# A mixture-of-experts kernel's weight loads, cut from 1152 KB into four pieces of 288 KB, with the order of the work around the first two expert groups changed

## The chip, the cores and the metric

The kernel runs on the eight cores of one Trainium2 chip. Each core has two of the sixteen batches; every core computes with all of the weights, which it loads from device memory itself. The metric is the device time in microseconds (us) of the slowest core, as the median of several runs.

## What is computed

The reference makes tokens from images (a real FFT of 16 x 16 patches, scaled and projected to 192 channels), appends text tokens, applies causal attention, and then a soft mixture of 64 experts with 16 slots each. The change lies in this last part:

```python
logits = jnp.einsum('bmd,npd->bmnp', x, phi_n)
D = jax.nn.softmax(logits, axis=1)
C = jax.nn.softmax(logits.reshape(bsz, m, n * p), axis=-1)
Xs = jnp.einsum('bmd,bmnp->bnpd', x, D)
hdn = _layernorm(Xs, ln_g[:, None, :], ln_b[:, None, :])
hdn = jnp.einsum('bnpd,ndh->bnph', hdn, w1) + b1[:, None, :]
hdn = jax.nn.gelu(hdn, approximate=False)
Ys = jnp.einsum('bnph,nhd->bnpd', hdn, w2) + b2[:, None, :]
Y = jnp.einsum('bsd,bms->bmd', Ys.reshape(bsz, n * p, d), C)
```

Here m is 325 tokens, d is 192, h is 384, n is 64 and p is 16. The weights w1 and w2 are 18.9 MB each in float32, 37.7 MB together.

## The kernel before, in words

Each engine has its own program, written out by hand; the engines meet through semaphores. Patches and attention come first. `dispatch_expert_phase` then makes the logits and both softmaxes, the slots' inputs (`slot_inputs`), their layer norm (`slot_statistics`, `slot_scale`), and their transposes (`slots_T`). A slot transpose belongs to a batch b and a half k of the experts: TensorE transposes into two PSUM banks of a ring of three (`VRING`), VectorE multiplies the result by the layer norm's gain into `xsT` and gives the banks back. `slots_in(i)` adds the bias of the layer norm for the eight experts of pair i, three instructions long; VectorE does it for pair 0, GpSimd for the others.

The experts go through eight groups, called pairs here (`NPAIR`). For pair i, `up(i)` multiplies the slots with w1 (24 matmuls in the program, 48 in the trace), ScalarE applies the gelu, `turn(i, half)` transposes the hidden values, `down(i)` multiplies with w2 (48 in the program, 96 in the trace), ScalarE and VectorE put the result together, and `combine(i)` adds it into the tokens. TensorE's order is up(i+1), turn(i), combine(i-1), down(i), so that it has other work while ScalarE and VectorE handle a pair. `keep_clock` is a run of matmuls on the identity whose result nobody reads.

The weights are 32 loads of 1152 KB, each four experts' w1 or w2: a pair needs two loads of w1 (halves 2i and 2i+1) and two of w2. There are eight buffers for w1 (`RING1`) and seven for w2 (`RING2`), many of them in space that earlier stages have used, so that a load waits for the last reader of that space. SyncE issues all of them, in one order, and each load also waits until the one two before it has landed:

```python
UNDER_WAY = 2

def behind_landed(eng, w, landed, value):
    if len(w.landings) >= UNDER_WAY:
        eng.wait_ge(*w.landings[-UNDER_WAY])
    w.landings.append((landed, value))
```

SyncE's order (lines 1863 to 1899) is: five loads of each kind, w1 half 5, w2 half 5, w1 and w2 half 6 once all slot inputs exist (L1882); then a wait for the last slot transpose (`v_filled`, L1885) and w1 half 7, which lies in space that is read until then; then the loop, where w1 halves 8 and up wait for the up group that has read their buffer (`h_filled`, L1890) and w2 halves 7 and up for the down group (`y_filled`, L1896). TensorE waits at the start of up(i) and down(i) for the two loads' own semaphores. Each of GpSimd's `of_slots` (L1360, a power of -1/2 for the layer norm) waits for VectorE's `svar_ready`.

Of the kernel before, what the change touches and what calls it, by code (L numbers as in the profile page):

```python
# [27 lines left out]
DB = D - P  # L28
# [16 lines left out]
ST = S // P  # L45
# [1192 lines left out]
def dispatch_expert_phase(nc, xsT, hb, phis, gb_in, ident, lg, e1T, xs0, e2s, weights, tokens, ident2, sel, b1f, b2f, b1s, b2s, swap,  # L1238
# [3 lines left out]
    with ExitStack() as ctx:  # L1242
# [76 lines left out]

        S_SLOTS = [L_IN + 2 * QT + 1 + 3 * k for k in range(ST // 2)]  # L1320
        VSTEPS = 10
        V_FIRST_HALF = VN - 2
        assert SN % RING == 2

        def store(eng, sem, b, t):
# [22 lines left out]
        def _(pool):  # L1348
# [4 lines left out]
                pool.wait_ge(var_ready, 1)  # L1353
                pool.tensor_tensor(rstd[:], var[:], half[:, 0:QT], ALU.pow).then_inc(rstd_ready, 1)

            def of_slots(b, u):
                for k in range(2):
                    c = slice(HT_SLOTS * k, HT_SLOTS * k + HT_SLOTS)
                    pool.wait_ge(svar_ready, 2 * b + k + 1)
                    pool.tensor_tensor(srstd[:, c], svar[:, c], half[:, c], ALU.pow).then_inc(srstd_ready, 1)  # L1360
# [13 lines left out]
            of_tokens(1, 1)  # L1374
            expert_constants()
            of_slots(B - 2, 0)
            of_slots(B - 1, 1)
            for i in range(NPAIR):
                if i >= 2:
                    pool.wait_ge(h_filled, i - 1)  # L1380
                if i >= 1:
                    pool.wait_ge(v_freed, VRING + (VN if GE * i >= HALF // 2 else V_FIRST_HALF))
                    slots_in(pool, i)
                if i == 0:
                    pool.memset(ys[:, :, :, D:D + 1], 1.0).then_inc(ones_set, 1)
                if i >= 3:

                    pool.wait_ge(y_filled, i - 2)
                    for k in range(2):
                        select_group(pool, sel, ident2, 2 * i + k).then_inc(sel_ready, 1)  # L1390

        @block.tensor
        def _(pe):
# [120 lines left out]
            def up_bias(i):  # L1514

                if i == 0:
                    pe.wait_ge(split_ready, 4)
                    pe.wait_ge(sel_set, SELS)
                    pe.wait_ge(s_freed, RING + SN - 3)
                for k in range(2):  # L1520
                    bias(hbank[k], b1s, 2 * i + k, HID)
                if i == 0:
                    pe.wait_ge(x_first, 3)
                else:
                    pe.wait_ge(x_ready, 3 * i)
# [16 lines left out]
            def down(i):  # L1542
# [5 lines left out]
                for k in range(2):  # L1548
                    bias(ybank[k], b2s, 2 * i + k, D)
                pe.wait_ge(t_read, 2 * i + 2)  # L1550
                for j in halves_in(i):
                    pe.wait_ge(weights.w2_in[j % RING2], 16 * (j // RING2 + 1))
                for t in range(HT2):
                    for e in range(GE):
                        w = weights.w2s[(2 * i + e // 2) % RING2]
# [46 lines left out]
            slots_T(0, 0)  # L1602
            slot_inputs(1, [2, 3], e1_half)
            assert s.n == SN
            slots_T(0, 1)
            slots_T(1, 0)
            keep_clock(pe, mbank, ident, 8)
            up(0, (0, 1, 2))
            for i in range(NPAIR):
                if i + 1 < NPAIR:  # L1610
                    up(i + 1, (0, 1, 2))
                if i == 0:
                    slots_T(1, 1)
                turn(i, 0)
                if i >= 1:
                    combine(i - 1, (0,))
                turn(i, 1)
                if i >= 1:
                    combine(i - 1, (1, 2))
                down(i)  # L1620
# [102 lines left out]
        def _(dve):  # L1723
# [108 lines left out]
            slot_statistics(1, 0, last_slots)  # L1832
            slots_T(0, 0)
            slot_scale(1, 1, 0)
            slots_T(0, 1)
            slots_T(1, 0)
            dve.wait_ge(v_freed, VRING + V_FIRST_HALF)
            slots_in(dve, 0)
            slot_statistics(1, 1, last_slots)
            slot_scale(1, 1, 1)  # L1840
            slots_T(1, 1)
# [22 lines left out]
        def _(sp):  # L1864
# [17 lines left out]
            sp.wait_ge(s_filled, SN)  # L1882
            load_w1(sp, weights, EARLY + 2)
            load_w2(sp, weights, EARLY + 2)
            sp.wait_ge(v_filled, VN)  # L1885
            sp.wait_ge(shifted, B * ST)
            load_w1(sp, weights, RING1 - 1)
            for i in range(NPAIR):

                sp.wait_ge(h_filled, i + 1)  # L1890
                for j in halves_in(i):
                    if j + RING1 < HALVES:
                        load_w1(sp, weights, j + RING1)

                if i >= 1:
                    sp.wait_ge(y_filled, i)  # L1896
                    for j in halves_in(i - 1):
                        if j + RING2 < HALVES:
                            load_w2(sp, weights, j + RING2)
            for t in range(QT):  # L1900
                store(sp, stored, 0, t)

# [26 lines left out]
class Weights:  # L1929
# [6 lines left out]
    def __init__(self, nc, ctx, w1, w2, phi_space, lg0_space, late_space):  # L1936
        self.w1, self.w2 = (x.rearrange("n a b -> (n a b)").rearrange("(j e r f) -> j r e f", e=2, r=P, f=WROW)
                            for x in (w1, w2))
        a = Alloc(nc, ctx, "wt")
        self.landings = []  # L1940
        self.w1_in = [a.sem(f"w1_in{j}") for j in range(RING1)]
        self.w2_in = [a.sem(f"w2_in{j}") for j in range(RING2)]
        self.w1s = [a.sb(f"w1{j}", [P, 2, WROW])[:] for j in range(EARLY)]
        self.w2s = [a.sb(f"w2{j}", [P, 2, WROW])[:] for j in range(EARLY)]

# [22 lines left out]
UNDER_WAY = 2


def behind_landed(eng, w, landed, value):

    if len(w.landings) >= UNDER_WAY:
        eng.wait_ge(*w.landings[-UNDER_WAY])
    w.landings.append((landed, value))


def load_w1(eng, w, j):

    behind_landed(eng, w, w.w1_in[j % RING1], 16 * (j // RING1 + 1))  # L1980
    eng.dma_start(w.w1s[j % RING1], w.w1[j]).then_inc(w.w1_in[j % RING1], 16)


def load_w2(eng, w, j):

    behind_landed(eng, w, w.w2_in[j % RING2], 16 * (j // RING2 + 1))
    eng.dma_start(w.w2s[j % RING2], w.w2[j]).then_inc(w.w2_in[j % RING2], 16)
# [112 lines left out]
```

## Time and profile before

| What | Value |
|---|---|
| Time before, median of 3 runs | 290.83 us (289.7 to 291.14) |
| The profiled execution | 289.62 us |
| Its span, slowest core (core 7) | 288.0 us |
| Spans of the eight cores | 281.9 to 288.0 us |
| Mean granted clock of TensorE, core 7 | 0.973 |
| TensorE matmuls, busy | 253.5 us (88%) |
| VectorE, ScalarE, GpSimd, busy | 133.3, 102.2 and 51.6 us |
| Read from device memory | 41.8 MB |

The profile is that of one execution on its slowest core, and its times start with the first instruction, so the span is shorter than the execution's time by what lies around the program. The first weight load is issued at 139.04 us; the first up group starts at 192.47 us and the last down group at 277.47 us. "issue" in the profile's rows is time in which an engine stood still and no semaphore explains it. The granted clock is given as a share: 1.00 is the upper of TensorE's two levels (2.4 GHz) and 0.50 the lower (1.2 GHz).

### The profile page before, as it was taken

The page shows a single profiled execution, that of the slowest core. Times are in us where ns is not written, and L with a number is a line of the kernel's source. Part 1 is how long each engine was busy: PE and PEld are TensorE (multiplying, and loading weights), DVE is VectorE, ACT ScalarE, POOL GpSimd, SP SyncE. Part 2 cuts the span into 40 slices and gives each one's busy share as a digit, 9 for nine tenths or more (in the row PEclk, how much of TensorE's full clock was granted, in tenths as well). Part 3 has the DMA queues.
Part 4 walks back from the last instruction along what each step waited for, and adds up shares of the span by engine and source line. Part 5 has one row for each costly group of instructions (what it writes and reads, how often), then busy time and mean ns, then how long its engine had stood idle before and what let it go on. Part 6 is the DMA issues. An engine that isn't in the chain of part 4 may idle for free.

```text
span 288.0 us, 7071 instructions; the slowest of 8 cores (281.9 to 288.0 us)
## 1 busy us (share of the span) xinstructions
PE 253.5 (88%) x2683; PEld 191.4 (66%) x2683; DVE 133.3 (46%) x345; ACT 102.2 (35%) x224; POOL 51.6 (18%) x95
## 2 busy tenths in 40 slices
PE   7998989999989888899899899986787996959963
PEld 3587967868657677557886798962553662827752
DVE  6338426678596673225672478772310120102123
ACT  2313067641675606733256576341110110101110
POOL 6101100000118661000420002106320230200000
PEclk9999999999999999999999999997998899779998
DMA  6594012000000000000589999672799799999502
GB/s 118 69 180 117 1 26 59 0 0 2 2 2 0 3 0 2 0 2 1 183 300 318 307 314 328 224 258 73 265 304 318 270 327 306 309 360 332 179 2 71
DMA packets 14226, 42.75 MB, mean 148 GB/s; under 512 B 1301, under 2 KB 5930, under 8 KB 14194
## 3 DMA queue, kind: packets, MB, share of 16 engines
q1 hardware_dynamic: 13564, 41.90, 46.0%
q10 hardware_dynamic: 630, 0.40, 0.7%
q8 instruction: 22, 0.36, 0.5%
q14 instruction: 10, 0.08, 0.1%
HBM read 41.80 MB, written 0.50 MB: 147 GB/s over the span
## 4 chain that ended last, share of the span: by engine, by line
PE 38%; issue 6%; DVE 5%; ACT 1%; POOL 1%; DVEq 0%; ACTq 0%; POOLq 0%
PE di_mbank L1508 6%; PE di_sbank L1558 6%; PE di_sbank L1474 6%; PE di_vbank L1574 5%; PE di_sbank L1539 3%; PE di_sbank L532 3%; PE di_sbank L1460 2%; PE di_sbank L1958 1%; DVE all_lg L1845 1%; PE di_sbank L1422 1%; PE di_vbank L1487 1%; PE di_sbank L1508 1%; PE di_sbank L1492 1%; PE di_mbank L1492 1%; DVE di_nms L1774 1%
## 5 line engine op out<-in xcount | busy, mean ns | idle before, releaser
L1102 DVE TENSOR_REDUCE at_mx<-at_vbank 128x1 f32<-128x326 f32 (+2 forms) x44 | 22.3, 554 | 8.5 <-PE at_vbank L724 8.5
L1845 DVE COPY all_lg<-di_sbank 128x384 f32<-128x384 f32 x16 | 8.9, 556 | 33.2 <-PE di_sbank L1539 33.2
L1574 PE MATMUL di_vbank<-ys,e2s 128*128 128x193 f32 (+1 forms) x96 | 19.8, 347 | 2.7 <-DVE ys L1849 2.7
L1711 ACT COPY ys<-di_sbank 128x192 f32<-128x192 f32 x16 | 4.3, 324 | 43.2 <-PE di_sbank L1558 43.2
L1849 DVE COPY_PREDICATED ys<-all_second,di_sbank 128x192 f32<-128x192 int32 x16 | 5.1, 371 | 30.9 <-ACT ys L1711 30.9
L1574 PEld LDWEIGHTS di_vbank<-ys,e2s 128*128 128x128 f32 (+1 forms) x96 | 15.9, 190 | 4.0 <-issue 3.4
L958 ACT CAST at_qT<-at_sbank 128x384 fp32r<-128x384 f32 x24 | 10.5, 493 | 17.0 <-PE at_sbank L687 17.0
L1703 ACT ACTIVATE hid<-di_mbank 128x384 f32<-128x384 f32 x8 | 3.9, 491 | 35.1 <-PE di_sbank L1508 35.1
L1539 PEld LDWEIGHTS di_sbank<-all_ident,hid 128*128 128x128 f32 x48 | 8.0, 228 | 9.9 <-issue 9.6
L1558 PE MATMUL di_sbank<-wt_w,all_lg 64*32 64x192 f32 x480 | 13.2, 325 | 0.8 <-DVE all_lg L1845 0.8
L1539 PE MATMUL di_sbank<-all_ident,hid 128*128 128x128 f32 x48 | 10.7, 331 | 3.1 <-DVE all_lg L1845 1.7
L1508 PE MATMUL di_sbank<-wt_w,di_xr 64*32 64x384 f32 x96 | 11.0, 560 | 2.5 <-issue 2.5
L687 PE MATMUL at_sbank<-attn_identr,attn_stk 128*128 128x128 f32 x108 | 12.6, 255 | 0.1
L1508 PE MATMUL di_mbank<-wt_w,xsT 64*32 64x384 f32 x96 | 11.0, 560 | 1.7 <-POOL xsT L1344 1.2
L386 PEld LDWEIGHTS pt_bank<-pt_wemb,pt_img 112*128 112x128 f32 (+1 forms) x64 | 12.3, 254 | 0.2
L386 PE MATMUL pt_bank<-pt_wemb,pt_img 112*128 112x192 f32 (+1 forms) x64 | 12.5, 353 | 0.0
L1360 POOL TENSOR_TENSOR di_srstd<-di_svar,di_half 128x4 f32<-128x4 f32 x4 | 4.1, 1028 | 44.9 <-DVE di_svar L1791 44.9
L966 ACT ACTIVATE at_probs<-at_sbank 128x396 f32<-128x396 f32 x24 | 10.2, 508 | 4.7 <-PE at_sbank L757 4.7
L1774 DVE TENSOR_REDUCE di_nms<-di_sbank 128x1 f32<-128x325 f32 x16 | 7.8, 489 | 8.6 <-PE di_sbank L1422 8.5
L1644 ACT ACTIVATE late<-di_sbank,di_nms 128x325 f32<-128x325 f32 x16 | 8.5, 533 | 8.8 <-DVE e2s L1777 8.8
L687 PEld LDWEIGHTS at_sbank<-attn_identr,attn_stk 128*128 128x128 f32 x108 | 10.5, 140 | 1.6 <-issue 1.0
L677 PE MATMUL at_sbank<-attn_wa,all_ident 128*128 128x192 f32 x58 | 11.0, 334 | 0.3 <-ACT at_qT L958 0.3
(299 smaller groups left out, 635.7 us busy)
## 6 DMA issues: line engine op xcount, KB each, us to landing
wt_w<-in_L_ffn_w_dram SPq DMA_DIRECT2D x18, 1152.0 KB, 7.4
late<-in_L_ffn_w_dram SPq DMA_DIRECT2D x6, 1152.0 KB, 7.3
after_phi<-in_L_ffn_w_dram SPq DMA_DIRECT2D x4, 1152.0 KB, 7.2
all_lg<-in_L_ffn_w_dram SPq DMA_DIRECT2D x2, 1152.0 KB, 7.7
w1last<-in_L_ffn_w_dram SPq DMA_DIRECT2D x2, 1152.0 KB, 6.3
pt_img<-in_x_dram SPq DMA_DIRECT2D x6, 196.0 KB, 6.8
phi_in<-in_L_ffn_phi_dram SPq DMA_DIRECT2D x1, 768.0 KB, 7.4
pt_pw_a<-in_L_tok_proj_w_dram SPq DMA_DIRECT2D x1, 216.0 KB, 2.9
```

The costliest lines, as they stand in the source:

```text
L386: mm = pe.matmul(bank[u * 2 + t][0:r, 0:D], px, wemb[:, p, :], start=(p == 0), stop=(p == PWS - 1))
L677: pe.matmul(o[:, 0:D], ident[:], wa[:, 0, :], start=True, stop=True)
L687: mm = pe.transpose(o[:, t * P:t * P + P].bitcast(F32R), stk[u][:, t, first + 2 * p:first + 2 * p + 2, :].bitcast(F32R), identr[:].bitcast ...
L958: act.copy(dst[:, p, :].bitcast(F32R), o[:, 0:LP].bitcast(F32R)).then_inc(s_freed, 1)
L1102: dve.tensor_reduce(mx[u][:, t, h0:h0 + 2 * n - 1:2], o[:, 0:n * keys].rearrange("p (n k) -> p n k", n=n), AX.X, ALU.max).then_inc(v_freed, 1)
L1474: mm = pe.matmul(o[:, j * (D + 1):(j + 1) * (D + 1)], lg[u][0:r, t, st * P:st * P + P], xn[u][0:r, t, :], start=(t == 0), stop=(t == QT - 1))
L1508: mm = pe.matmul(hbank[k][EC * e:EC * e + EC, 0:HID], xsT[r, t, GE * i + e, 0:EC] if k == 0 else xr[i % 2][r, t, e, :], w[r, e % 2, HID * ...
L1539: mm = pe.transpose(tbank[:, t * P:t * P + P], hid[i % 2][:, :, DT * half + t:HID:HT2], ident[:])
L1558: mm = pe.matmul(ybank[k][EC * e:EC * e + EC, 0:D], hT[r, t, EC * e:EC * e + EC], w[r, e % 2, D * t:D * t + D], start=False, stop=(t == HT ...
L1574: mm = pe.matmul(cbank[t][0:r, b * (D + 1):(b + 1) * (D + 1)], e2s[b][:, i, t * P:t * P + r], ys[:, b, i % YS, :], start=(i == 0 and b == ...
L1774: dve.tensor_reduce(nms[u][:, n:n + 1], o[:, 0:L], AX.X, ALU.max, negate=True)
L1845: dve.tensor_copy(hT[:, DT * half:DT * half + DT, :], tbank[:, 0:HID].rearrange("p (t c) -> p t c", t=DT)).then_inc(t_read, 1)
```

## The change

It has two parts. The first is in the weight loads. Each of the 32 loads becomes four DMAs of 64 partitions and one of the load's two rows (288 KB, contiguous in device memory), and each waits until the DMA four before it has landed. The semaphore of every load is replaced by one, `landed`, that SyncE itself raises when it has waited for the last quarter of a load, which happens as it issues the last quarter of the load after; `last_landed` does this for the end of the list. TensorE waits for a count, the place of the load in the list `LOADS`. The second part is in the order. SyncE waits for `v_filled` and loads w1 half 7 after halves 8 and 9 and no longer before. TensorE and VectorE handle the transposes of the experts' first half for both batches first (`slots_T(1, 0)` ahead of `slots_T(0, 1)`), `V_FIRST_HALF` falls accordingly, VectorE's `slots_in(0)` moves ahead of its `slots_T(0, 1)`, GpSimd's `slots_in(1)` ahead of its last power instruction, and TensorE runs six `keep_clock` matmuls between up(0) and up(1).

```diff
-        V_FIRST_HALF = VN - 2
+        V_FIRST_HALF = VN - 4
...
             of_slots(B - 2, 0)
-            of_slots(B - 1, 1)
+            of_slots(B - 1, 1, (0,))
+            pool.wait_ge(v_freed, VRING + V_FIRST_HALF)
+            slots_in(pool, 1)
+            of_slots(B - 1, 1, (1,))
...
-                for j in halves_in(i):
-                    pe.wait_ge(weights.w1_in[j % RING1], 16 * (j // RING1 + 1))
+                pe.wait_ge(weights.landed, in_order(1, halves_in(i)))
...
+            slots_T(1, 0)
             slots_T(0, 1)
-            slots_T(1, 0)
             keep_clock(pe, mbank, ident, 8)
             up(0, (0, 1, 2))
+            pe.wait_ge(s_freed, RING + SN - 2)
+            keep_clock(pe, tbank, ident, 6)
...
             slot_scale(1, 1, 0)
-            slots_T(0, 1)
             slots_T(1, 0)
             dve.wait_ge(v_freed, VRING + V_FIRST_HALF)
             slots_in(dve, 0)
+            slots_T(0, 1)
...
-            sp.wait_ge(v_filled, VN)
-            sp.wait_ge(shifted, B * ST)
-            load_w1(sp, weights, RING1 - 1)
             for i in range(NPAIR):
...
+                if i == 0:
+                    sp.wait_ge(v_filled, VN)
+                    sp.wait_ge(shifted, B * ST)
+                    load_w1(sp, weights, RING1 - 1)
...
+            last_landed(sp, weights)
...
+PARTS = 4
+LOADS = [(k, j) for j in range(EARLY + 1) for k in (1, 2)] \
+    + [(k, j) for j in range(EARLY + 1, EARLY + 3) for k in (1, 2)] \
+    + [(1, j) for j in (8, 9, 7, 10, 11)] + [(2, 7), (2, 8), (1, 12), (1, 13), (2, 9), (2, 10), (1, 14), (1, 15)] \
+    + [(2, j) for j in range(11, HALVES)]
...
+def load(eng, w, k, j):
+
+    assert LOADS[w.started // PARTS] == (k, j)
+    dst, src = (w.w1s[j % RING1], w.w1[j]) if k == 1 else (w.w2s[j % RING2], w.w2[j])
+    for q in range(PARTS):
+        behind_landed(eng, w)
+        r = slice(DB * (q % 2), DB * (q % 2) + DB)
+        eng.dma_start(dst[r, q // 2, :], src[r, q // 2, :]).then_inc(w.part_in[w.started % (2 * PARTS)], 16)
+        w.started += 1
...
+def behind_landed(eng, w):
+
+    n = w.started - PARTS
+    if n >= 0:
+        eng.wait_ge(w.part_in[n % (2 * PARTS)], 16 * (n // (2 * PARTS) + 1))
+        if n % PARTS == PARTS - 1:
+            eng.sem_inc(w.landed, 1)
```

The rows below are each engine's instructions in program order, with line, operation, output, inputs and shape; `late`, `wt_w`, `w1last` are weight buffers, and in brackets stand the semaphores waited for. First TensorE, from the end of up(0) to the start of up(1), before:

```order
L1508 MATMUL di_mbank<-wt_w,xsT 32x384
L1508 MATMUL di_sbank<-wt_w,di_xr 32x384
L1492 MATMUL di_mbank<-all_b1s,sel 128x384 [waits di_h_used]
L1492 MATMUL di_sbank<-all_b1s,sel 128x384
L1508 MATMUL di_mbank<-wt_w,xsT 32x384 [waits di_x_ready,wt_w1_in2,wt_w1_in3]
```

and now:

```order
L1510 MATMUL di_mbank<-wt_w,xsT 32x384
L1510 MATMUL di_sbank<-wt_w,di_xr 32x384
L1963 MATMUL di_sbank<-all_ident 128x128 [waits di_s_freed]
L1963 MATMUL di_sbank<-all_ident 128x128 x5
L1494 MATMUL di_mbank<-all_b1s,sel 128x384 [waits di_h_used]
L1494 MATMUL di_sbank<-all_b1s,sel 128x384
L1510 MATMUL di_mbank<-wt_w,xsT 32x384 [waits di_x_ready,wt_landed]
```

Six identity matmuls stand ahead of the bias matmuls that wait for the gelu of pair 0, and the two load semaphores have become one count. Next GpSimd, around its first `slots_in`, before:

```order
L1360 TENSOR_TENSOR di_srstd<-di_svar,di_half 128x4 [waits di_svar_ready] x4
L1385 MEMSET ys 128x8
L1341 TENSOR_TENSOR di_xr<-xsT 128x12x16 [waits di_v_freed]
L1341 TENSOR_TENSOR di_xr<-xsT 128x12x16
L1344 TENSOR_TENSOR xsT<-xsT 128x3x4x32 [waits di_x_ready]
```

and now:

```order
L1360 TENSOR_TENSOR di_srstd<-di_svar,di_half 128x4 [waits di_svar_ready] x3
L1341 TENSOR_TENSOR di_xr<-xsT 128x12x16 [waits di_v_freed]
L1341 TENSOR_TENSOR di_xr<-xsT 128x12x16
L1344 TENSOR_TENSOR xsT<-xsT 128x3x4x32 [waits di_x_ready]
L1360 TENSOR_TENSOR di_srstd<-di_svar,di_half 128x4 [waits di_svar_ready]
```

`slots_in(1)` has moved ahead of the fourth power instruction, which waits for VectorE's last slot statistics. Last SyncE, from w1 half 6 on, before:

```order
L1981 DMA late<-in_L_ffn_w_dram 128x2x1152 [waits di_s_filled,wt_w1_in5]
L1987 DMA late<-in_L_ffn_w_dram 128x2x1152 [waits wt_w2_in5]
L1981 DMA w1last<-in_L_ffn_w_dram 128x2x1152 [waits di_v_filled,di_shifted,wt_w1_in6]
L1981 DMA wt_w<-in_L_ffn_w_dram 128x2x1152 [waits di_h_filled,wt_w2_in6]
L1981 DMA wt_w<-in_L_ffn_w_dram 128x2x1152 [waits wt_w1_in7]
```

and now, with most quarters left out:

```order
L1992 DMA late<-in_L_ffn_w_dram 64x1152 [waits di_s_filled,wt_part_in4]
...
L1992 DMA wt_w<-in_L_ffn_w_dram 64x1152 [waits di_h_filled,wt_part_in4]
L1992 DMA wt_w<-in_L_ffn_w_dram 64x1152 [waits wt_part_in5]
...
L1992 DMA w1last<-in_L_ffn_w_dram 64x1152 [waits di_v_filled,di_shifted,wt_part_in4]
...
L1992 DMA wt_w<-in_L_ffn_w_dram 64x1152 [waits di_h_filled,wt_part_in0]
```

The wait for the last slot transpose stands behind the two loads that need only up(0) to have finished, and no longer ahead of them.

## Rows read from the trace of the kernel before

**Rows 1.** Order of time, SyncE: start us, us, what; of the first fourteen loads.

```profile
139.04 0.40 SPq L1981 DMA_DIRECT2D wt_w<-in_L_ffn_w_dram  x1
...
145.87 0.37 SPq L1981 DMA_DIRECT2D wt_w<-in_L_ffn_w_dram  x1
...
175.29 0.37 SPq L1981 DMA_DIRECT2D all_lg<-in_L_ffn_w_dram  x1
...
188.05 0.37 SPq L1981 DMA_DIRECT2D late<-in_L_ffn_w_dram  x1
```

**Rows 2.** The same view, the eighteen loads after (x4, x2: merged).

```profile
202.40 0.37 SPq L1981 DMA_DIRECT2D w1last<-in_L_ffn_w_dram  x1
202.91 12.32 SPq L1981 DMA_DIRECT2D wt_w<-in_L_ffn_w_dram  x4
...
261.27 3.82 SPq L1987 DMA_DIRECT2D wt_w<-in_L_ffn_w_dram  x2
```

**Rows 3.** Who waited for whom, SyncE: us in total, times, longest us.

```profile
SPq L1885 <- PE di_vbank L1487: 13.3, 1, 13.3
```

**Rows 4.** Stretches: us, busy PE PEld DVE ACT POOL, PEclk, DMA share, GB/s.

```profile
205.42:215.35 9.93, 8.49 (x174) 6.08 (x181) 1.76 (x4) 1.42 (x4) 2.35 (x5) 1.00 0.99 345
215.35:228.09 12.74, 10.55 (x174) 6.47 (x181) 1.75 (x4) 1.42 (x4) 2.35 (x5) 0.87 0.96 338
228.09:236.47 8.38, 8.23 (x174) 5.86 (x182) 1.76 (x4) 1.41 (x4) 2.35 (x5) 1.00 0.76 266
236.47:249.53 13.06, 10.50 (x174) 7.20 (x173) 1.76 (x4) 1.41 (x4) 2.35 (x5) 0.87 0.96 298
249.53:262.61 13.08, 9.93 (x175) 6.54 (x180) 1.75 (x4) 1.42 (x4) 0.53 (x2) 0.87 0.99 330
262.61:270.93 8.32, 8.17 (x175) 5.80 (x180) 1.76 (x4) 1.42 (x4) 0.00 (x0) 1.00 0.93 324
...
277.47:288.00 10.53, 4.31 (x108) 3.50 (x108) 3.18 (x11) 0.54 (x2) 0.00 (x0) 0.91 0.16 50
```

**Rows 5.** Who waited for whom, TensorE, 200 to 282 us.

```profile
PE di_mbank L1508 <- issue: 5.0, 2, 3.0
...
PE di_sbank L1508 <- issue: 2.5, 1, 2.5
...
PE di_sbank L1539 <- issue: 1.4, 1, 1.4
```

**Rows 6.** The same view, 50 to 138 us: its longest row.

```profile
PE at_sbank L763 <- ACT at_probs L966: 2.7, 6, 0.6
```

**Rows 7.** The page: TensorE busy us and instructions; DMA share in 40 slices; queue q8.

```profile
PE 253.5 (88%) x2683; PEld 191.4 (66%) x2683; DVE 133.3 (46%) x345; ACT 102.2 (35%) x224; POOL 51.6 (18%) x95
...
DMA  6594012000000000000589999672799799999502
...
q8 instruction: 22, 0.36, 0.5%
```

**Rows 8.** Order of time, TensorE, around up(0), up(1); [idle before, releaser].

```profile
189.66 1.95 PE L1958 MATMUL di_mbank<-all_ident 128*128 128x128 f32 x16
...
195.81 0.41 PE L1492 MATMUL di_mbank<-all_b1s,sel 128*128 128x384 f32 x1 [1.17 <-ACT hid L1703]
...
197.59 0.82 PE L1508 MATMUL di_mbank<-wt_w,xsT 64*32 64x384 f32 x1 [1.20 <-POOL xsT L1344]
...
201.25 0.96 PE L1487 MATMUL di_vbank<-all_ident,di_xsn 128*128 128x128 f32 x6
```

**Rows 9.** Order of time, GpSimd: the first slots_in(1) instructions.

```profile
195.13 1.01 POOL L1341 TENSOR_TENSOR di_xr<-xsT 128x192 f32<-128x192 f32 x2
```

**Rows 10.** Stretches as in rows 4: small rows arriving early, and after an issue at 188.05.

```profile
17.00:17.50 0.50, 0.50 (x10) 0.15 (x4) 0.00 (x0) 0.00 (x0) 0.00 (x0) 1.00 1.01 336
18.50:19.30 0.80, 0.80 (x7) 0.50 (x5) 0.00 (x0) 0.00 (x0) 0.00 (x0) 1.00 1.08 146
188.00:189.00 1.00, 0.29 (x3) 0.13 (x2) 0.94 (x2) 1.00 (x2) 0.00 (x0) 1.00 0.02 8
```

More of the change, by code:

```diff
@@ L1354, in of_tokens, with of_slots @@
                 pool.tensor_tensor(rstd[:], var[:], half[:, 0:QT], ALU.pow).then_inc(rstd_ready, 1)
-            def of_slots(b, u):
-                for k in range(2):
+            def of_slots(b, u, halves=(0, 1)):
+                for k in halves:
                     c = slice(HT_SLOTS * k, HT_SLOTS * k + HT_SLOTS)
@@ L1380, in _ @@
                     pool.wait_ge(h_filled, i - 1)
-                if i >= 1:
                     pool.wait_ge(v_freed, VRING + (VN if GE * i >= HALF // 2 else V_FIRST_HALF))
@@ L1550, in down @@
                 pe.wait_ge(t_read, 2 * i + 2)
-                for j in halves_in(i):
-                    pe.wait_ge(weights.w2_in[j % RING2], 16 * (j // RING2 + 1))
+                pe.wait_ge(weights.landed, in_order(2, halves_in(i)))
                 for t in range(HT2):
@@ L1939, in __init__ @@
         a = Alloc(nc, ctx, "wt")
-        self.landings = []
-        self.w1_in = [a.sem(f"w1_in{j}") for j in range(RING1)]
-        self.w2_in = [a.sem(f"w2_in{j}") for j in range(RING2)]
+        self.started = 0
+        self.part_in = [a.sem(f"part_in{q}") for q in range(2 * PARTS)]
+        self.landed = a.sem("landed")
         self.w1s = [a.sb(f"w1{j}", [P, 2, WROW])[:] for j in range(EARLY)]
@@ L1965, in select_group, with in_order, last_landed @@
                            ident2[:, n:n + PAIR_E - 1:2].unsqueeze(2).to_broadcast([P, GE, EC]))
[L1968 to L1975, printed above, removed]
+PARTS = 4
[3 more added lines that the diff above has]
+    + [(2, j) for j in range(11, HALVES)]
+def in_order(k, js):
+    return max(LOADS.index((k, j)) for j in js if j < HALVES) + 1
+def load(eng, w, k, j):
[12 more added lines that the diff above has]
+            eng.sem_inc(w.landed, 1)
+def last_landed(eng, w):
+    for _ in range(PARTS):
+        behind_landed(eng, w)
+        w.started += 1
 def load_w1(eng, w, j):
-    behind_landed(eng, w, w.w1_in[j % RING1], 16 * (j // RING1 + 1))
-    eng.dma_start(w.w1s[j % RING1], w.w1[j]).then_inc(w.w1_in[j % RING1], 16)
+    load(eng, w, 1, j)
 def load_w2(eng, w, j):
-    behind_landed(eng, w, w.w2_in[j % RING2], 16 * (j // RING2 + 1))
-    eng.dma_start(w.w2s[j % RING2], w.w2[j]).then_inc(w.w2_in[j % RING2], 16)
+    load(eng, w, 2, j)
 def fusion_kernel(nc, i, out):
```

## The prediction

> **What bounds the kernel now.** I read the loads first, then the experts' stretches, then the waits. SyncE issues fourteen loads between 139.04 and some 188.5 us [rows 1], and the other eighteen from 202.40 to 264.72 us (the second of the last pair: 261.27 + 3.82 - 0.37) [rows 2]. In between it stands 13.3 us at L1885, where it waits for the last slot transpose, which is in TensorE's order behind up(1) [rows 3]. From 202.91 on the sixteen intervals between issues have a mean of (264.72 - 202.91) / 16 = 3.86 us, and in the first stage the eight loads from 145.87 to 175.29 us took 3.68 us each [rows 1, 2]. With a load of 1152 KB (1.18 MB) this is 306 and 321 GB/s, while the DMA engines are 0.93 to 0.99 busy in most of the experts' stretches [rows 4]. So the loads are a chain of their own, near its limit while it runs, that stands still for a while before 202 us.
>
> TensorE is the other chain. The six stretches from one down group to the next do the same work, yet they take 9.93, 12.74, 8.38, 13.06, 13.08 and 8.32 us [rows 4]. The two clean ones have a granted clock of 1.00 (2.4 GHz); the three longest have 0.87, a part of them at the lower level (1.2 GHz). What the long ones hold are stops in the midst of matmuls that no semaphore explains: 5.0 us in two, 2.5 and 1.4 us [rows 5]. In 50 to 138 us the longest row of such waits is one for ScalarE, 0.6 us at most at a time [rows 6], and the DMA engines stand idle there [rows 7]. Queue q8 moved 22 packets of 0.36 MB together, 16 KB each, and TensorE ran 2 x 2683 = 5366 matmuls and weight loads [rows 7], that is 244 instructions a packet. I take q8 for TensorE's instruction stream, and the stops for its packets coming late behind weight loads; that is an inference, since no row names it.
>
> **What the change does, part by part.**
>
> *The first two groups.* up(1) waits today until 197.59 us for GpSimd's `slots_in(1)` [rows 8], which begins only at 195.13 us, behind the fourth power instruction [rows 9]. After the change it needs nothing later than the first half's transposes, so it is done well before. Its bias matmuls start at 195.81 us, after a gap of 1.17 us for the gelu [rows 8]; six identity matmuls fill that gap: eight cost 1.95 us [rows 8], so six 1.5 us, which is 0.3 us more than the gap. up(1) now takes from 197.59 to the transposes at 201.25 us [rows 8], 3.7 us, with single matmuls of 0.82 us; the granted clock fell after the two gaps in front of it. At the upper level it would take half, 1.85 us, from 195.81 + 0.6 + 0.3 = 196.7 to 198.6 us. That is 2.7 us earlier. The earlier `slots_in(0)` may give up(0) a few tenths more; I count nothing. VectorE's delayed `slots_T(0, 1)` is needed first by a late pair, so it is covered.
>
> *The stops.* If the instruction packets come in time, the stretches fall to the clean ones' mean of 8.35 us: 9.93 + 12.74 + 13.06 + 13.08 - 4 x 8.35 = 15.4 us [rows 4]. With four quarters, 1152 KB at most lie ahead of a packet where 2304 KB do now. TensorE alone would then start the last down group at 277.47 - 2.7 - 15.4 = 259.4 us.
>
> *The loads.* What is late next is the last load. After the change w1 halves 8 and 9 wait only for up(0), which ends at 195.81 - 1.17 = 194.64 us [rows 8], when the fourteenth load is still coming in; the wait for the last transpose stands behind those two loads, some 8 us of stream, and will have been met. So the stream has no standstill left but the gates of the first stage. The first data came 1.0 us after an issue (8 GB/s in the first us, [rows 10]), so the stream starts at 140.0 us, and with u us for each load the last has landed at 140.0 + 32 u.
>
> What is u? Today a whole load is left under way when SyncE sees one landed, 3.86 us of stream. After the change three quarters are left, 2.9 us, against 1.0 us to the first data and some 0.4 us to issue. SyncE itself needs 4 x 0.4 = 1.6 us a load, since an issue takes 0.37 us [rows 1], which the stream covers. So on the average the stream doesn't run dry, but it has less room for a DMA engine that lags. I take 4.0 us, 0.14 us above the present pace, because this is nearest to the same bytes in the same rows. The lower bound is 3.68 us [rows 1]. The upper one comes from the nearest transfers to fewer partitions and with short rows: 146 GB/s in 18.50 to 19.30 us, or 8.1 us a load; but the images, which go to 48 partitions, moved at 336 GB/s in 17.00 to 17.50 us [rows 10], so partitions alone need not slow it.
>
> Counting by SyncE costs nothing that I can find: a load counts when the next load's last quarter is issued, and wherever SyncE stops at a gate, the load before that gate is needed only some groups later. The last load counts after down(6), which is ahead of down(7) in any case.
>
> *The sum.* With u = 4.0 the last load lands at 268.0 us, later than TensorE's 259.4 us: the last down group waits for it. From its start to the end are 10.53 us now [rows 4]. TensorE will have stood still before it, so I add 1.6 us for matmuls at the lower level, about what up(1) loses today (3.7 - 1.85 = 1.85 us), a little less as much of the tail lies on other engines. The span is 268.0 + 10.5 + 1.6 = 280.1 us against 288.0 us. The profiled execution took 289.62 us, 1.62 more than its span, and the median of the runs, 290.83 us, is 1.21 us above that. So 281.7 us for such an execution and **282.9 us** for the median.
>
> **Rivals.**
>
> *The stream slows down (slower).* Place: each quarter's landing, which alone lets the fourth one after it be issued. Smaller DMAs, and half the partitions in each, could make u larger. All 32 loads are on the path, so each 0.1 us of u costs 3.2 us, and the gain is gone at u = (288.0 - 12.1 - 140.0) / 32 = 4.25 us, that is 278 GB/s. At 4.4 us the time is 295.7 us, at 5.0 us 314.9 us. For it speaks that the stream's present pace is near its limit with twice the bytes under way, and that it falls to 146 GB/s with short rows; against it the 336 GB/s to 48 partitions [rows 10]. The Trainium skill states such a mechanism (SBUF — State Buffer, "Door 1: The DMA port swizzle" and "Can I just issue two DMAs to hit both halves?"): 64 partitions reach half the ports, 196 GB/s measured, and two such DMAs in different halves don't add up. An estimate by that page's 196 GB/s is 6.0 us a load and some 347 us; the 336 GB/s don't agree with it, though only half a microsecond long. A chance of 0.24 for slower than 292.3 us this way, about 0.15 of it above 298 us.
>
> *The stops stay.* If what delays a packet of instructions is not the bytes under way, the stretches remain, the loads are in time, and only the first groups gain: 290.83 - 2.7 = 288.1 us. For it: stretches with a DMA share of 0.99 are both long and short of stops (9.93 and 13.08 us, [rows 4]), so load on the DMA engines alone doesn't decide. Against: no such stop without loads [rows 6, 7]. The Trainium skill says that a DMA engine takes turns between its queues after each whole packet (DMA: Bandwidth & Descriptors, "Queues, rings and completion order"); if a packet did not shrink with the load, this rival would hold. A chance of 0.09.
>
> *The pace meets the break-even* (u of 4.20 to 4.29 us): no difference, 0.07. *Faster than the range*, both chains without the costs that I added: 0.02.
>
> **How the numbers follow.** My forecast, u from 3.68 to 4.20 us, has 0.58: 140 + 32 x 3.68 + 12.1 + 2.8 = 272.7 us at the one end, though the gates of the first stage keep it from that (the thirteenth load is not issued before some 188 us [rows 1]; 188 + 1.0 + 20 x 3.68 + 12.1 + 2.8 = 277.5 us, and without the 1.6 us 275.9 us), and 289.3 us at the other. The range is 275 to 298 us: it takes in the forecast, the stops that stay, the break-even and the slow stream up to u = 4.47 us, and leaves out the slow stream beyond (0.15) and the 0.02. Half a per cent of 290.83 us is 1.45 us, about what a measurement can tell from no change: faster is below 289.4 us, slower above 292.3 us. Faster: 0.58, 0.07 of the stops' 0.09, and 0.02, together 0.67. Same: 0.07 and 0.02, 0.09. Slower: 0.24.
>
> **What would show it.** In the changed kernel's profile the issues should run on without the 13.3 us wait, four to a load, a load each 4.0 us; the last quarter should land at some 268 us and the last down group start then. up(1) should end near 198.6 us at a granted clock of 1.00, and the stretches in the middle should take about 8.4 us, the later ones longer and ended by waits for loads, no longer by "issue" in the midst of matmuls. The prediction is wrong in its price if the loads pace off 4.25 us or more, and wrong in its mechanism if the stops are there as before, or if the last down group starts long after the last landing.

## The result: 326.66 us, 12% slower, and the profile after

| What | Before | After |
|---|---|---|
| Median of the runs | 290.99 us (289.7 to 291.47) | 326.66 us (325.02 to 338.17) |
| Ratio, 95% interval | 1 | 1.1215 [1.1154, 1.1276] |
| The profiled execution | 289.62 us | 326.45 us |
| Its span, slowest core | 288.0 us (core 7) | 324.9 us (core 2) |
| Mean granted clock, that core | 0.973 | 0.924 |

In some executions, that of 338.17 us among them, the cores of a die have a lower granted clock and the time is some per cent longer, and the ratios, like the times of the experiments below, are of the other executions.

The page of the changed kernel first: TensorE's busy time, the DMA engines' share and rate in 40 slices, the chain that ended last, and the weight quarters with their median time from issue to landing.

```profile
PE 257.6 (79%) x2692; PEld 194.5 (60%) x2695; DVE 134.0 (41%) x345; ACT 102.2 (31%) x224; POOL 52.2 (16%) x95
...
DMA  6690030000000000079999999999999999999801
GB/s 123 94 205 9 0 74 2 0 2 2 2 3 0 2 0 2 1 168 220 230 223 232 227 228 216 227 229 233 234 221 217 228 222 231 218 236 212 203 28 62
...
DMA 51%; PE 2%; issue 2%; SPq 1%; DVE 1%; ACT 0%; DVEq 0%; ACTq 0%
...
wt_w<-in_L_ffn_w_dram SPq DMA_DIRECT2D x72, 288.0 KB, 5.0
```

TensorE's work is what it was, 257.6 us against 253.5 us [rows 7], but the chain that ended last is now made of loads (51% of the span). The DMA engines are 0.9 busy or more in each full slice of the loads, yet they move some 225 GB/s there, where shares of 0.93 to 0.99 meant 298 to 345 GB/s before [rows 4]. Stretches of the same kernel say it more exactly (columns as in rows 4; the first row is for later).

```profile
17.00:17.50 0.50, 0.34 (x7) 0.18 (x3) 0.11 (x1) 0.00 (x0) 0.00 (x0) 1.00 1.13 179
140.00:188.00 48.00, 45.87 (x313) 40.78 (x312) 30.04 (x91) 27.26 (x58) 7.91 (x14) 1.00 0.96 224
190.00:240.00 50.00, 31.48 (x556) 21.01 (x558) 11.49 (x30) 5.26 (x14) 11.44 (x21) 0.83 0.96 226
240.00:300.00 60.00, 35.79 (x600) 23.94 (x584) 7.02 (x16) 5.65 (x16) 5.25 (x12) 0.83 0.96 225
311.00:324.90 13.90, 8.04 (x108) 6.09 (x108) 3.37 (x11) 0.54 (x2) 0.00 (x0) 0.62 0.12 38
```

A share of 0.96 at 224 to 226 GB/s is the thing to see: the engines are not idle, each byte takes them longer. SyncE's order of time shows how even the stream is (start, us, what, merged):

```profile
139.01 40.10 SPq L1992 DMA_DIRECT2D wt_w<-in_L_ffn_w_dram  x32
...
211.88 9.35 SPq L1992 DMA_DIRECT2D wt_w<-in_L_ffn_w_dram  x8
221.99 4.37 SPq L1992 DMA_DIRECT2D w1last<-in_L_ffn_w_dram  x4
...
296.19 11.25 SPq L1992 DMA_DIRECT2D wt_w<-in_L_ffn_w_dram  x8
```

From the fifteenth load at 211.88 to the thirty-first at 296.19 us lie 16 loads, (296.19 - 211.88) / 16 = 5.27 us each; the wait of 13.3 us [rows 3] is gone, and w1 half 7 (`w1last`) goes out at 221.99 us behind the two loads it was moved behind. Next, who waited for whom on TensorE, 200 to 320 us:

```profile
PE di_sbank L1558 <- SPq L2002: 27.8, 5, 11.3
PE di_mbank L1510 <- SPq L2002: 15.9, 1, 15.9
...
PE di_mbank L1510 <- issue: 0.6, 2, 0.5
```

The five and the one waits for SyncE's count of landed loads are 27.8 + 15.9 = 43.7 us. The stops without a semaphore, 8.9 us before [rows 5], are 0.6 us. Around up(1), TensorE's order of time reads:

```profile
194.39 1.60 PE L1963 MATMUL di_sbank<-all_ident 128*128 128x128 f32 x12
195.75 0.42 PE L1494 MATMUL di_mbank<-all_b1s,sel 128*128 128x384 f32 x1
...
198.38 0.95 PE L1489 MATMUL di_vbank<-all_ident,di_xsn 128*128 128x128 f32 x6
```

The six identity matmuls (12 in the trace) took 1.60 us, and up(1) gave way to the transposes at 198.38 us, where 201.25 us stood before [rows 8]. And the last down group, in the same view further on:

```profile
310.97 4.33 PE L1558 MATMUL di_sbank<-wt_w,all_lg 64*32 64x192 f32 x96 [4.34 <-SPq L2002]
```

It starts at 310.97 us, on a load, where 277.47 us began the tail of before [rows 4].

### The profile page after: what moved, and what is told of

Read it like the earlier page. It is cut to its first block, busy times and chain, and to the rows that moved or that the text cites. A ratio compares the mean times of both kernels' runs of the same rounds, so it can differ in the third digit from the quotient of the medians.

```text
span 324.9 us, 7303 instructions; the slowest of 8 cores (319.3 to 324.9 us)
## 1 busy us (share of the span) xinstructions
PE 257.6 (79%) x2692; PEld 194.5 (60%) x2695; DVE 134.0 (41%) x345; ACT 102.2 (31%) x224; POOL 52.2 (16%) x95
## 4 chain that ended last, share of the span: by engine, by line
DMA 51%; PE 2%; issue 2%; SPq 1%; DVE 1%; ACT 0%; DVEq 0%; ACTq 0%
DMA wt_w<-in_L_ffn_w_dram 29%; DMA late<-in_L_ffn_w_dram 10%; DMA after_phi<-in_L_ffn_w_dram 6%; DMA all_lg<-in_L_ffn_w_dram 4%; DMA w1last<-in_L_ffn_w_dram 3%; PE di_sbank L1558 1%; PE di_vbank L1574 1%; SPq L1992 1%; DVE all_h L1862 0%; DVE ys L1851 0%; ACT ys L1713 0%; SPq L2002 0%; SPq L2000 0%; DVE di_rec L1857 0%; DVEq L1242 0%
## 5 line engine op out<-in xcount | busy, mean ns | idle before, releaser
L1558 PE MATMUL di_sbank<-wt_w,all_lg 64*32 64x192 f32 x480 | 19.1, 421 | 27.2 <-SPq L2002 26.4
L1558 PEld LDWEIGHTS di_sbank<-wt_w,all_lg 64*32 64x32 f32 x480 | 13.3, 136 | 30.4 <-issue 28.1
L1510 PE MATMUL di_mbank<-late,xsT 64*32 64x384 f32 x24 | 6.1, 654 | 15.9 <-SPq L2002 15.9
L958 ACT CAST at_qT<-at_sbank 128x384 fp32r<-128x384 f32 x24 | 10.5, 492 | 17.1 <-PE at_sbank L687 17.1
L1510 PEld LDWEIGHTS di_mbank<-late,xsT 64*32 64x32 f32 x24 | 1.7, 134 | 18.6 <-issue 18.6
L1341 POOL TENSOR_TENSOR di_xr<-xsT 128x192 f32<-128x192 f32 x14 | 7.3, 545 | 33.7 <-PE di_sbank L1510 30.1
L1540 PE MATMUL di_sbank<-all_ident,hid 128*128 128x128 f32 x48 | 10.3, 324 | 2.0 <-DVE all_lg L1847 2.0
## 6 DMA issues: line engine op xcount, KB each, us to landing
wt_w<-in_L_ffn_w_dram SPq DMA_DIRECT2D x72, 288.0 KB, 5.0
late<-in_L_ffn_w_dram SPq DMA_DIRECT2D x24, 288.0 KB, 5.1
after_phi<-in_L_ffn_w_dram SPq DMA_DIRECT2D x16, 288.0 KB, 4.8
all_lg<-in_L_ffn_w_dram SPq DMA_DIRECT2D x8, 288.0 KB, 5.7
w1last<-in_L_ffn_w_dram SPq DMA_DIRECT2D x8, 288.0 KB, 5.0
```

The source lines that it names most:

```text
L958: act.copy(dst[:, p, :].bitcast(F32R), o[:, 0:LP].bitcast(F32R)).then_inc(s_freed, 1)
L1510: mm = pe.matmul(hbank[k][EC * e:EC * e + EC, 0:HID], xsT[r, t, GE * i + e, 0:EC] if k == 0 else xr[i % 2][r, t, e, :], w[r, e % 2, HID * ...
L1540: mm = pe.transpose(tbank[:, t * P:t * P + P], hid[i % 2][:, :, DT * half + t:HID:HT2], ident[:])
L1558: mm = pe.matmul(ybank[k][EC * e:EC * e + EC, 0:D], hT[r, t, EC * e:EC * e + EC], w[r, e % 2, D * t:D * t + D], start=False, stop=(t == HT ...
```

## The experiments

Each kernel ran beside the kernel before on the same chip, and its ratio is against the executions of before that went with it. "Under way" is what may be issued and not yet landed; "left" what is still under way when SyncE sees one piece landed. The pace is the time from the first issue of the fifteenth load to that of the last, over 17, on the slowest core and as the mean of the eight (before, where the fifteenth comes out of a standstill, it is taken from the sixteenth, over 16). "Engine time a row" is worked out from the stretch 215 to 255 us of each trace's slowest core: DMA share x 16 engines x 4608 bytes / rate (before, with 0.92 and 306 GB/s: 222 ns). In the diffs `...` stands for lines left out, and the `.then_inc(...)` that ends each `dma_start` line is left off.

| Kernel | One DMA | Under way, left (KB) | Pace, us a load: slowest core, mean | Engine time a row, ns | Time, us | Ratio |
|---|---|---|---|---|---|---|
| before | whole load | 2304, 1152 | 3.86, 3.93 | 222 | 290.99 | 1 |
| after | 64 adjoining partitions | 1152, 864 | 5.22, 5.21 | 313 | 326.45 | 1.1215 |
| e3_eight_under_way | 64 adjoining | 2304, 2016 | 4.66, 4.19 | 300 | 305.24 | 1.0490 |
| e1_spread | every second partition | 1152, 864 | 4.67, 4.58 | 236 | 302.58 | 1.0402 |
| e2_columns | 128 partitions, half a row | 1152, 864 | 4.54, 4.50 | 242 | 301.25 | 1.0377 |
| e5_spread_eight | every second | 2304, 2016 | 3.61, 3.61 | 229 | 288.71 | 0.9910 |
| e9_spread_six | every second | 1728, 1440 | 3.91, 3.83 | 230 | 283.38 | 0.9715 |
| e7_rows_two | 128 partitions, one row | 1152, 576 | 5.10, 5.07 | 237 | 319.13 | 1.0996 |
| e6_rows_three | 128 partitions, one row | 1728, 1152 | 4.16, 4.02 | 228 | 287.46 | 0.9883 |
| e4_whole_loads | whole load | 2304, 1152 | 3.79, 3.78 | 222 | 283.98 | 0.9757 |

**Which partitions a quarter goes to.** e1_spread changes one line of the kernel after, so that a quarter goes to every second partition:

```diff
-        r = slice(DB * (q % 2), DB * (q % 2) + DB)
+        r = slice(q % 2, P, 2)
```

> The changed kernel, but each quarter takes every second partition (0, 2, 4, ... or 1, 3, 5, ...) and no longer partitions 0 to 63 or 64 to 127. Same bytes, same number of DMAs, same four under way, same rows of 4608 B. Theory 1 (pieces of one half of the partitions make the DMA engines share half of the ways into the on-chip memory): a load takes 3.7 to 4.1 us, rows of 4608 B take some 180 to 230 ns on the average and no longer 309 ns, the time is 275 to 287 us. Theory 2 (1152 KB under way are too few) and theory 3 (a DMA of 288 KB has a fixed price): unchanged, 5.2 us a load, 323 to 330 us.

It took 302.58 us, ratio 1.0402 [1.0330, 1.0474], between what theory 1 and the other two had said. The stretch from 215 to 255 us of the kernel after, and then of this one:

```profile
215.00:255.00 40.00, 22.84 (x390) 14.36 (x390) 4.71 (x11) 3.95 (x12) 6.26 (x15) 0.79 0.96 226
```

```profile
215.00:255.00 40.00, 30.62 (x516) 19.84 (x522) 5.68 (x14) 4.63 (x14) 7.45 (x17) 0.83 0.83 259
```

The rate rises from 226 to 259 GB/s while the share falls from 0.96 to 0.83: a row now costs an engine 236 ns instead of 313, but the engines stand still for a sixth of the time. So there are two costs. e2_columns gives each quarter all 128 partitions, half a row each:

```diff
-        r = slice(DB * (q % 2), DB * (q % 2) + DB)
+        c = slice(WROW // 2 * (q % 2), WROW // 2 * (q % 2) + WROW // 2)
-        eng.dma_start(dst[r, q // 2, :], src[r, q // 2, :])
+        eng.dma_start(dst[:, q // 2, c], src[:, q // 2, c])
```

> The changed kernel, but each quarter is half of a row of all 128 partitions (128 x 2304 B, still 288 KB, four under way). Theory 1: all partitions are reached, so 3.7 to 4.3 us a load (rows half as long may cost a little) and 275 to 293 us. Theories 2 and 3: 5.2 us a load or more, 323 us or more.

301.25 us, 1.0377 [1.0256, 1.0499], the same as e1_spread within the intervals: the shorter rows of 2304 bytes cost nothing to speak of, and 64 partitions are as good as 128 if they lie spread out.

**Writing or reading.** Adjoining partitions of a quarter are also adjoining rows in device memory. e12_half_on_chip writes to 64 adjoining partitions what it reads from every second row; e13_half_in_memory does the reverse.

```diff
+        v = slice(q % 2, P, 2)
-        eng.dma_start(dst[r, q // 2, :], src[r, q // 2, :])
+        eng.dma_start(dst[r, q // 2, :], src[v, q // 2, :])
```

```diff
+        v = slice(q % 2, P, 2)
-        eng.dma_start(dst[r, q // 2, :], src[r, q // 2, :])
+        eng.dma_start(dst[v, q // 2, :], src[r, q // 2, :])
```

> The changed kernel (quarters, four under way), with each quarter read from every second row of the load in device memory and written to partitions 0 to 63 or 64 to 127. Rows of the weights so come to other partitions than their own; the amount of work is the same. If the half of the partitions that is written is what slows the rows: 5.1 to 5.3 us a load, as the change, 323 to 330 us. If the 288 KB in one piece of device memory are: 4.5 to 4.8 us a load, as the spread quarters, 299 to 306 us.

> The reverse: each quarter is read from 288 KB in one piece of device memory and written to every second partition. Rows of the weights so come to other partitions than their own; the amount of work is the same. If the half of the partitions is what slows the rows: 4.5 to 4.8 us a load, 299 to 306 us. If the one piece of device memory is: 5.1 to 5.3 us a load, 323 to 330 us.

e12 took 324.73 us, 1.1186 [1.1002, 1.1369], e13 302.61 us, 1.0424 [1.0264, 1.0584]. Their stretches from 215 to 255 us, e12 first:

```profile
215.00:255.00 40.00, 23.50 (x397) 15.56 (x398) 5.06 (x12) 3.70 (x10) 6.52 (x13) 0.83 0.94 223
```

```profile
215.00:255.00 40.00, 26.42 (x448) 17.80 (x456) 4.63 (x10) 3.70 (x10) 6.52 (x13) 0.83 0.80 247
```

e12 is the kernel after over again (0.94 busy at 223 GB/s, 311 ns a row), e13 is e1_spread (0.80 at 247 GB/s, 239 ns). The dear rows come from writing to 64 adjoining partitions, and not from reading.

**How much is under way.** e3_eight_under_way keeps the adjoining partitions and lets eight quarters be under way; a number `UNDER` takes the place of `PARTS` in the waits and the semaphores.

```diff
+UNDER = 8
...
-    n = w.started - PARTS
+    n = w.started - UNDER
```

> The changed kernel with eight quarters under way, 2304 KB as before the change. Theory 1: unchanged, 5.2 us a load, 322 to 329 us, and a quarter takes some 10 us to land and no longer 5. Theory 2: the pace of before, 3.7 to 4.0 us a load, 278 to 288 us. Theory 3: unchanged or, if only the landing is dear, as theory 2.

305.24 us, 1.0490 [1.0392, 1.0588]. The same stretch, first on the slowest core and then on the fastest:

```profile
215.00:255.00 40.00, 31.38 (x504) 20.71 (x503) 5.82 (x13) 4.24 (x12) 7.05 (x15) 0.84 1.03 253
```

```profile
215.00:255.00 40.00, 31.45 (x596) 20.47 (x588) 5.90 (x14) 4.78 (x14) 7.58 (x17) 0.93 1.03 318
```

The share is 1.03 on every core, as full as it gets, yet the rates lie anywhere from 253 to 318 GB/s (mean 290) and the paces from 3.82 to 4.66 us a load (mean 4.19): with the same bytes under way as before, the partitions alone have a price that differs from core to core, and 4.66 us is the dearest core. e5_spread_eight joins both edits (the line of e1_spread and `UNDER = 8`).

> Quarters of every second partition, eight under way (2304 KB). If the two prices found so far (half of the partitions; only 1152 KB under way) are all there is, both are gone: 3.6 to 3.9 us a load, TensorE's stops are back (7 to 11 us of issue waits in matmuls of the experts), 281 to 288 us, as the whole loads in the new order. If each DMA of 288 KB has a price of its own (four times as many landings), 4.2 us a load or more and 293 us or more.

288.71 us, 0.9910 [0.9865, 0.9956], with the best pace of all, 3.61 us a load:

```profile
215.00:255.00 40.00, 33.42 (x638) 21.35 (x645) 5.90 (x14) 4.79 (x14) 7.57 (x17) 0.91 1.00 322
```

So quarters as such cost the stream nothing, and each of the two costs is there alone. In means of the eight cores, the partitions alone add 0.58 us to 3.61 us (4.19), the fewer bytes under way 0.97 us (4.58), and both together 1.60 us (5.21): they add up. The time of e5_spread_eight is all the same 4.7 us above that of the whole loads of e4_whole_loads below, with as many bytes under way; TensorE's stops are 8.6 us in it and 3.3 us in e4 (means of the eight cores), for a reason that stays open. e7_rows_two asks for the bytes alone: halves of a load, one of its two rows for all partitions, two under way.

```diff
-PARTS = 4
+PARTS = 2
+UNDER = 2
...
-        eng.dma_start(dst[r, q // 2, :], src[r, q // 2, :])
+        eng.dma_start(dst[:, q, :], src[:, q, :])
```

> New order, pieces of one row of all 128 partitions (576 KB), two under way: 1152 KB as in the quarters. Depth theory: the pace of the spread quarters, 4.4 to 4.8 us a load or worse, since after a landing one piece is left and no longer three; 300 to 312 us, stops of 1 us or less. If the number of DMAs were what costs: 3.9 to 4.1 us a load, 283 to 290 us.

319.13 us, 1.0996 [1.0939, 1.1053], with all partitions in every DMA, and slower still than the 300 to 312 us expected. The stretch, and TensorE's waits from 196 to 320 us:

```profile
215.00:255.00 40.00, 25.51 (x403) 16.28 (x402) 5.27 (x12) 4.24 (x12) 7.05 (x15) 0.82 0.76 236
```

```profile
PE di_sbank L1558 <- SPq L2002: 27.3, 4, 10.6
PE di_mbank L1510 <- SPq L2002: 9.9, 1, 9.9
...
PE di_sbank L1558 <- issue: 1.5, 1, 1.5
```

A quarter of the engines' time is idle, and only 576 KB are left when a piece has landed. e6_rows_three has `UNDER = 3`:

> New order, each load in two pieces of one row of all 128 partitions (576 KB), three under way (1728 KB). Depth theory: between the paces at 1152 and 2304 KB, 3.8 to 4.1 us a load, and between their stops, 2 to 5 us of them; 278 to 290 us. If the depth must be 2304 KB for the full pace, 4.2 us or more and 293 us or more.

287.46 us, 0.9883 [0.9853, 0.9913], at 4.16 us a load. Pieces to all or to every second partition pace at 5.10 us (576 KB left), 4.67 and 4.54 us (864 left) with 1152 KB under way, at 4.16 us (1152 left) and 3.91 us (1440 left) with 1728 KB, and at 3.79 us (1152 left) and 3.61 us (2016 left) with 2304 KB. More bytes under way make the stream faster, and so, with as many under way, do smaller pieces, which leave more.

**The order.** e4_whole_loads keeps the new order and the counting and takes whole loads, two under way:

```diff
-PARTS = 4
+PARTS = 1
+UNDER = 2
...
-        eng.dma_start(dst[r, q // 2, :], src[r, q // 2, :])
+        eng.dma_start(dst, src)
```

> The changed order alone: whole loads of 1152 KB, two under way, counted by SyncE, everything else as after the change. All theories: 3.7 to 3.9 us a load, no standstill of 13 us, up(1) ends near 198.6 us. If the stops of TensorE come from the bytes under way (my theory of them), they stay and the time is 286 to 290 us; if they don't, 278 to 284 us.

283.98 us, 0.9757 [0.9680, 0.9834]. SyncE's order of time, from the end of up(0) on, and TensorE's stops:

```profile
196.17 4.18 SPq L1992 DMA_DIRECT2D wt_w<-in_L_ffn_w_dram  x2
202.81 0.37 SPq L1992 DMA_DIRECT2D w1last<-in_L_ffn_w_dram  x1
208.17 11.76 SPq L1992 DMA_DIRECT2D wt_w<-in_L_ffn_w_dram  x4
```

```profile
PE di_mbank L1510 <- issue: 3.9, 2, 2.2
PE di_sbank L1558 <- issue: 3.8, 2, 2.8
```

w1 halves 8 and 9 go out at 196.17 us, `w1last` at 202.81: the stream no longer stands still. The stops are 7.7 us on this core, the slowest, and 3.3 us in the mean of the eight; before, that mean was 8.1 us. The bytes under way are those of before, so my theory of the stops, which put this kernel at 286 to 290 us, missed. e8_old_order is the reverse, the quarters of the kernel after in the order of before (all order edits of the diff undone).

> The quarters as in the change (64 partitions, four under way), with the order of before the change. The stream of 5.2 us a load is the only chain: its first fourteen loads end behind the last slot transpose, so the wait of 13.3 us is gone in any case, and the order gives nothing: 324 to 330 us. If the order's 7 us add to it: 331 to 336 us.

326.26 us, 1.1217 [1.1153, 1.1281], the same as with the new order. Under the slow stream the order is worth nothing.

e10_moves_only is e4_whole_loads with w1 half 7 back at its place of before, as the diff shows; e11_loads_only is the other part of the order alone, w1 half 7 behind halves 8 and 9, with all other work as it was ordered before.

```diff
+            sp.wait_ge(v_filled, VN)
+            sp.wait_ge(shifted, B * ST)
+            load_w1(sp, weights, RING1 - 1)
             for i in range(NPAIR):
...
-                if i == 0:
-                    sp.wait_ge(v_filled, VN)
-                    sp.wait_ge(shifted, B * ST)
-                    load_w1(sp, weights, RING1 - 1)
```

> Whole loads of 1152 KB, two under way, w1 half 7 ahead of halves 8 and 9 behind the last slot transpose, as before the change; all other moves of the change (transposes, slots_in, six identity matmuls). Theory: up(1) ends 2.7 us earlier and the stops stay; the last transpose comes earlier too, so the standstill shrinks from 13.3 to some 10.5 us. 287 to 289.5 us. If the early groups don't reach the end: 290 to 292 us.

> Whole loads of 1152 KB, two under way, w1 half 7 behind halves 8 and 9, all else in the order of before. The standstill of 13.3 us is nearly gone, the last load lands some 5 us earlier than before; since TensorE, with its stops, sets the end, that should give 0 to 3 us: 287 to 291 us. If loads were what held TensorE back in the long stretches, 283 to 286 us.

e10 took 287.30 us, 0.9837 [0.9790, 0.9884], e11 284.82 us, 0.9754 [0.9703, 0.9804]: moving one load brought as much as the whole new order, and more than the 0 to 3 us that I had expected of it. In e10 SyncE still waits for the last slot transpose (us in total, times, longest):

```profile
SPq L1887 <- PE di_vbank L1489: 10.7, 1, 10.7
```

Both kernels also count landed loads. e14_count_only therefore keeps the counting, with whole loads, and moves nothing.

> The kernel before with whole loads, two under way, in the order of before everywhere; only the counting of landed loads by SyncE and TensorE's wait for a count are taken over. The theory puts the gain of 2.5 per cent that moving one load brought down to the place of the load: then this kernel, which moves nothing, takes 290 to 292 us, with the wait of some 13 us for the last slot transpose still there and stops of TensorE of 8 to 10 us in the experts. The rival says that part of that gain came from the counting, which changes when TensorE's instructions for the waits are fetched and when it sees a load: then 286 to 289 us.

289.61 us, 0.9940 [0.9887, 0.9993], with the wait as it was:

```profile
SPq L1883 <- PE di_vbank L1487: 13.2, 1, 13.2
```

The counting brings some 0.6% (0.1 to 1.1%); the rest of e11's 2.5% is the place of the load. The stops of TensorE, mean of the eight cores, fall with it: 8.1 us before, 7.1 in e14, 5.5 in e11, 5.4 in e10, 3.3 in e4. In e14 they are short where waits for loads are long: the four cores on which TensorE waited 2.1 to 5.3 us for a load have stops of 3.7 to 5.5 us, the four that waited 0.2 us at most have 9.1 to 10.3 us.

**The best of both.** e9_spread_six takes the new order, every second partition, and six quarters under way (`UNDER = 6`).

> New order, quarters of every second partition, six under way (1728 KB). By the paces at four (4.67 us) and eight (3.61 us) 3.8 to 4.2 us a load, by the stops at 1152 and 2304 KB 3 to 6 us of issue waits in the experts' matmuls; 281 to 289 us. It beats the whole loads in the new order (283.98 us) only if the pace is 3.8 us or less.

283.38 us, 0.9715 [0.9663, 0.9766], the fastest measured, though its interval and that of e4_whole_loads overlap. Its stretch from 215 to 255 us, its waits on TensorE, and for comparison the stops of e5_spread_eight:

```profile
215.00:255.00 40.00, 34.39 (x601) 22.95 (x608) 7.03 (x16) 5.66 (x16) 7.59 (x17) 0.96 0.98 314
```

```profile
PE di_sbank L1558 <- issue: 3.5, 2, 1.8
...
PE di_sbank L1558 <- SPq L2003: 1.9, 2, 1.1
PE di_mbank L1510 <- issue: 1.4, 2, 0.7
```

```profile
PE di_sbank L1558 <- issue: 4.5, 2, 2.8
PE di_mbank L1510 <- issue: 4.2, 2, 2.6
```

Its stream is slower than that of e5_spread_eight (3.91 against 3.61 us a load), and it is 5.3 us faster: the stops are 3.5 + 1.4 = 4.9 us against 4.5 + 4.2 = 8.7 us (means of the eight cores: 4.4 and 8.6 us). In e9 the last load and TensorE come to the last down group together (269.85 and 270.05 us), in e5 the loads are done ten microseconds before it (264.60 and 274.10 us).

## Why the prediction was wrong

**The price of a load failed.** "I take 4.0 us, 0.14 us above the present pace" stands against 5.22 us, past the break-even of 4.25 us. By the prediction's own sum, 140 + 32 x 5.22 + 12.1 + 2.8 gives 321.9 us; the measured 326.66 us are 4.8 us more: the last down group starts at 310.97 us and not at 307.0 us (+4.0), the tail takes 324.9 - 311.0 = 13.9 us and not 12.1 us (+1.8; clock 0.62, last row of the stretches), and the median lies 1.8 and not 2.8 us above the span (-1.0). The mechanism of the rival that was given 0.24 is what happened, and two arguments kept it there.

*The 336 GB/s.* I set "the 336 GB/s to 48 partitions" against a price for 64 partitions. That row is half a microsecond of one core [rows 10]. In the same half microsecond of the same execution the other seven cores moved 89 to 158 GB/s, and the kernel after, with the same images, shows 179 GB/s (first row of the stretches above). Three microseconds around it, on the core of the row, show:

```profile
15.50:18.50 3.00, 3.00 (x41) 2.05 (x36) 1.11 (x2) 0.00 (x0) 0.00 (x0) 1.00 0.94 161
```

161 GB/s, at a share of 0.94. The row was the peak of a transfer and no pace, and spoke against nothing. The whole transfer can't be called proof for the rival either, since its rows have 896 bytes and each of its DMAs goes to 16 partitions, so that short rows may be what slows it. The Trainium skill (SBUF — State Buffer, "Door 1: The DMA port swizzle") states that partitions 0 to 63 reach half of the ports, with some 218 GB/s as a ceiling; that would be a reason why a row to adjoining partitions takes longer. The 223 to 226 GB/s at four quarters under way agree within 4%; the 253 to 318 GB/s of e3_eight_under_way are above what one half would allow, so two halves under way together do add up, on some cores a good deal. That every second partition goes at the full rate (e5, 322 GB/s) agrees with the same rule, since these reach all ports. The runs show which partitions are dear to write; that the ports are the reason is the page's account and was not tested by itself.

*The reserve.* "Three quarters are left, 2.9 us, against 1.0 us to the first data and some 0.4 us to issue" held that 1152 KB are enough. They are not: with pieces to all or to every second partition, the pace was 4.54 to 4.67 us with 1152 KB under way in quarters and 5.10 us in halves of a load, and it took 2304 KB to come to 3.61 and 3.79 us. A mean of stream time over a mean delay missed that a quarter counts as landed only when its slowest row has; in the trace's records of e1_spread from 215 to 255 us, half of the rows take 178 ns and one in twenty over 600 ns. That these late rows are what drains the stream is my reading; no run took them away.

**What held.** The order did what its steps said: up(1) ended at 198.38 us (198.6 forecast), the wait of 13.3 us went, and whole loads in the new order took 283.98 us, near the forecast of 282.9 us, but by luck, since the path is another: the stops shrank and did not vanish, and the loads paced at 3.79 us. SyncE's counting cost nothing (e14_count_only).

**The stops** followed the bytes under way in part. Means of the eight cores: 0.8 us after, 1.0 in e1_spread, 1.5 in e2_columns, 1.8 in e7_rows_two (all 1152 KB); 4.3 and 4.4 us in e6 and e9 (1728 KB); 8.6 and 10.5 us in e5 and e3, and 8.1 us before (2304 KB). That is the predicted direction, and the stops did not stay. That the bytes are the reason is not shown: in the four kernels with 1152 KB TensorE also stood 18 to 42 us waiting for loads (means), and such waits may hide stops, as e14 suggests. The fairer pair is e9 and e5 (4.4 and 8.6 us, with 1.5 and 0 us of such waits). But e4_whole_loads has 3.3 us with 2304 KB, so the bytes don't decide alone; the order of the loads does something too, and how is open. That queue q8's packets are TensorE's instructions remains an inference.

**The order's worth under a slow stream** I had not priced: e8_old_order shows that nothing ahead of the loads counts when the last load is late by tens of microseconds.

## What to carry to other kernels

When a transfer is cut into pieces, ask two things of each piece: which partitions it writes (every second one kept the rate, one half did not) and how many bytes are under way, in all and once one piece has landed; here, on eight busy cores, 2304 KB in all kept the pace and 1152 KB did not. Read a bound from a whole transfer and from all cores, never from the best half microsecond of one. And price the loads and the engine together: among the quarters to every second partition, more bytes under way made the stream faster and TensorE's stops longer, so the best setting lay between.

## What the runs showed of the hardware that was not expected

- A row of 4608 bytes costs a DMA engine 222 to 239 ns when a DMA writes to all or to every second partition, and 311 to 313 ns when it writes to 64 adjoining ones with 1152 KB under way (after, e12; share and rate of 215 to 255 us, slowest core of each trace), with the engines 0.94 to 0.96 busy. With 2304 KB under way the price to 64 adjoining partitions is 238 to 300 ns, core by core (e3). Where it is read from makes no difference (e12, e13).
- Engines can be idle a quarter of the time with DMAs always under way: 0.76 busy at 236 GB/s with two pieces of 576 KB.
- Moving one load behind two others, with the counting, gave 2.5%, more than the 0 to 3 us of standstill at stake; the counting alone gave 0.6%. The stops of TensorE fell with the move from 8.1 to 5.5 us in the mean, for a reason that stays open.
